# Reciprocal roots from two reciprocals, two first loads split, one result group moved to another engine

## The diff under test

Three things. `newton` becomes `inverse` (1/v, issued behind the variance) and `root_inverse` (half of 1/sd plus half of sd/v), for the degrees, the layer norms and the batch norms. The first load of four matrices becomes W and the other three, and the load of the first group becomes its first batch and its other three, with a semaphore for each. Result group 13 is scaled by ScalarE in place of VectorE, and VectorE takes the statistics of groups 14 and 15 without a scaling between them.

```diff
-        first_in, mats_in, vecs_in = sem("first_in"), sem("mats_in"), sem("vecs_in")
+        first_in, graph_in, mats_in, vecs_in = sem("first_in"), sem("graph_in"), sem("mats_in"), sem("vecs_in")
+        x_first = sem("x_first")
         lw_in = [sem("lw_in0"), sem("lw_in1")]
 ...
         LAST_LN = ((0, range(2)), (0, range(2, Q)), (1, range(Q)), (2, range(Q)), (3, range(2)), (3, range(2, Q)))
-        DVE_LAST = (11, 13, 15)
+        DVE_LAST = (11, 15)
 ...
         def _(sp):
-            sp.dma_start(mats[:, 0:NFIRST * P], mats_d[:, 0:NFIRST * P]).then_inc(first_in, 16)
+            sp.dma_start(mats[:, 0:P], mats_d[:, 0:P]).then_inc(first_in, 16)
+            sp.dma_start(mats[:, P:NFIRST * P], mats_d[:, P:NFIRST * P]).then_inc(graph_in, 16)
 ...
-            def data_stationary(q, data, moving, done):
+            def data_stationary(q, data, moving, done, rest_in=None):
                 for k in range(GB):
+                    if k and rest_in:
+                        pe.wait_ge(rest_in, 16)
                     last = nc.tensor.matmul(bank[q][:, k * P:(k + 1) * P], data[:, q, k * P:(k + 1) * P],
 ...
                 for q in range(Q):
-                    pe.wait_ge(x_in[q], r * 16 + 16)
+                    if r or q:
+                        pe.wait_ge(x_in[q], r * 16 + 16)
+                    else:
+                        pe.wait_ge(x_first, 16)
                     if r:
                         pe.wait_ge(g_lo_ready, (r - 1) * Q + q + 1)
-                    data_stationary(q, xt_in, wg0, xw_done)
+                    data_stationary(q, xt_in, wg0, xw_done, None if r or q else x_in[0])
                 if r:
                     one_step((r - 1) * Q + 2)
+                else:
+                    pe.wait_ge(graph_in, 16)
                 for q in range(Q):
 ...
         def _(act):
-            act.dma_start(xt_in[:, 0, :].rearrange("p (b s) -> p b s", b=GB), xT_d[:, 0:GB, :]).then_inc(x_in[0], 16)
+            act.dma_start(xt_in[:, 0, 0:P], xT_d[:, 0, :]).then_inc(x_first, 16)
+            act.dma_start(xt_in[:, 0, P:].rearrange("p (b s) -> p b s", b=GB - 1), xT_d[:, 1:GB, :]).then_inc(x_in[0], 16)
             act.wait_ge(deg_ready, 1)
 ...
             scale_group(4, 0)
+            scale_group(4, 1)
             last_root(5)
 ...
-            def newton(st, v, sd, r, t):
 ...
+            def inverse(st, v, t):
 ...
+                st.then(V.reciprocal(t, v))
 ...
+            def root_inverse(st, sd, r, t):
 ...
+                st.settle()
                 st.then(V.reciprocal(r, sd))
+                st.then(V.scalar_tensor_tensor(out=t, in0=t, scalar=0.5, in1=sd, op0=ALU.mult, op1=ALU.mult))
                 st.settle()
-                st.then(V.scalar_tensor_tensor(out=t, in0=r, scalar=-0.5, in1=r, op0=ALU.mult, op1=ALU.mult))
-                st.settle()
-                st.then(V.tensor_tensor(t, t, v, ALU.mult))
-                st.settle()
-                st.then(V.scalar_tensor_tensor(out=r, in0=t, scalar=1.5, in1=r, op0=ALU.add, op1=ALU.mult))
+                st.then(V.scalar_tensor_tensor(out=r, in0=r, scalar=0.5, in1=t, op0=ALU.mult, op1=ALU.add))
                 st.settle()
 ...
             def degree_roots(st):
+                dve.wait_ge(deg_ready, 1)
+                inverse(st, dsm[:, 3:4], dsm[:, 6:7])
                 dve.wait_ge(deg_root, 1)
-                newton(st, dsm[:, 3:4], dsm[:, 4:5], dsm[:, 5:6], dsm[:, 6:7])
+                root_inverse(st, dsm[:, 4:5], dsm[:, 5:6], dsm[:, 6:7])
                 st.then(V.memset(anorm[:, :], 0.0))
 ...
-            dve.wait_ge(first_in, 16)
+            dve.wait_ge(graph_in, 16)
             degrees(set_up)
 ...
-            def ln_variance(st, half, var_sem):
+            def ln_variance(st, half, var_sem, count):
                 me, qe, mo, qo = (lnst[:, half, :, k] for k in (1, 2, 4, 5))
 ...
                 st.then(V.tensor_tensor(msum, me, mo, ALU.add))
+                dve.wait_ge(var_sem, count)
+                inverse(st, v, t)
 ...
                 dve.wait_ge(sd_sem, count)
-                newton(st, v, sd, r, t)
+                root_inverse(st, sd, r, t)
                 V.scalar_tensor_tensor(out=nm, in0=msum, scalar=-0.5, in1=r, op0=ALU.mult,
 ...
                     raw_stats(6, 7)
-                    ln_variance(ln, 1, ln_var)
+                    ln_variance(ln, 1, ln_var, 2)
                     normalise(0, 3)
 ...
                     raw_stats(3)
-                    ln_variance(ln, 0, ln_var)
+                    ln_variance(ln, 0, ln_var, 1)
                 elif (s, k) == (1, FIRST_P4 + 5):
 ...
                         group_stats(behind[q])
-                ln_variance(ln, r % 2, ln_var)
+                ln_variance(ln, r % 2, ln_var, r + 1)
                 dve.wait_ge(x1_act, 2 * (r - 1))
 ...
                 bst.then(V.tensor_scalar(neg, mean, -1.0, None, ALU.mult))
+                dve.wait_ge(bn_var, count)
+                inverse(bst, v, t)
                 dve.wait_ge(bn_sd, count)
-                newton(bst, v, sd, r, t)
+                root_inverse(bst, sd, r, t)
                 bst.then(V.tensor_tensor(scale, r, vecs[:, g0:g0 + n], ALU.mult))
 ...
                                        op1=ALU.add).then_inc(ln2_var, 1)
+                dve.wait_ge(ln2_var, u + 1)
+                inverse(ln2, v, lnsm[:, r % 2, 3, own])
 ...
                 own = slice(qs.start * GB, qs.stop * GB)
-                t, f, v, sd = (lnsm[:, r % 2, k, own] for k in (3, 4, 5, 6))
+                t, f, sd = (lnsm[:, r % 2, k, own] for k in (3, 4, 6))
                 dve.wait_ge(ln2_sd, u + 1)
 ...
                     dve.wait_ge(*normalised(r - 2, Q - 1))
+                ln2.settle()
                 ln2.then(V.reciprocal(f, sd))
+                ln2.then(V.scalar_tensor_tensor(out=t, in0=t, scalar=0.5, in1=sd, op0=ALU.mult, op1=ALU.mult))
                 ln2.settle()
-                ln2.then(V.scalar_tensor_tensor(out=t, in0=f, scalar=-0.5, in1=f, op0=ALU.mult, op1=ALU.mult))
-                ln2.settle()
-                ln2.then(V.tensor_tensor(t, t, v, ALU.mult))
-                ln2.settle()
-                V.scalar_tensor_tensor(out=f, in0=t, scalar=1.5, in1=f, op0=ALU.add,
-                                       op1=ALU.mult).then_inc(ln2_ready, 1)
+                V.scalar_tensor_tensor(out=f, in0=f, scalar=0.5, in1=t, op0=ALU.mult,
+                                       op1=ALU.add).then_inc(ln2_ready, 1)
 ...
             last_factor(4)
-            last_stats(5, 2)
-            scale_group(4, 1)
-            last_stats(5, 3)
+            last_stats(5, 2, 3)
             last_variance(5)
```

## The program it belongs to

```python
B, T, D = 64, 128, 128
def block0(x):                                # graph network, then LSTMs over windows of 1 to 4
    h = relu(einsum('ts,bsh->bth', adj, x @ Wg0 + bg0))
    h = relu(einsum('ts,bsh->bth', adj, h @ Wg1 + bg1))
    for p in range(1, 5):                     # last state of each window of p positions
        h = h.at[:, idx(p), :].set(lstm_last(Wih[p-1], Whh[p-1], bih[p-1], bhh[p-1], windows(h, p)))
    return h
def block1(x):                                # normalised graph, two batch norms over all rows
    An = adj + eye
    dinv = rsqrt(An.sum(0) + An.sum(1) - diagonal(An))
    agg = einsum('nm,bmd->bnd', An * dinv[:, None] * dinv[None, :], x)
    h = relu(batchnorm(agg.reshape(-1, D) @ W1.T + b1, g1, be1))
    return batchnorm(h @ W2.T + b2, g2, be2)
x = layernorm(x + block0(x))                  # (x - mean) / sqrt(var + 1e-5), last axis
x = layernorm(x + block1(x))
```

## The kernel as it stood

| | us |
|---|---|
| median of 3 executions | 434.18 (433.85 to 434.44) |
| the profiled execution, its own time | 434.64 |
| its span in the profile | 432.7 |

### One profiled run, no edit

How to read it: one execution, slowest core, us unless ns; L and a number is a source line. 1 busy time by engine, 2 the same in 40 slices (tenths; PEclk the granted TensorE clock), 3 DMA queues, 4 the chain that set the end, 5 groups by cost and what they waited for, 6 DMA issues and landing times.

```text
span 432.7 us, 5715 instructions
## 1 busy us (share of the span) xinstructions
PE 412.6 (95%) x2082; PEld 328.6 (76%) x2082; DVE 333.4 (77%) x720; ACT 293.3 (68%) x530; POOL 22.1 (5%) x32
## 2 busy tenths in 40 slices
PE   8999999998999999999999999989999999999892
PEld 8999998975878788999998888778766753444771
DVE  4577778677778779677787788888799777688986
ACT  1466666676768766686766755568987895991574
POOL 2820000000000000000000000000000000000700
PEclk9999999999999999999999999999999999999997
DMA  8220200009000000000000000000000000000045
GB/s 320 108 98 1 98 2 0 2 0 362 27 0 2 0 1 2 0 2 0 0 2 0 2 0 0 2 1 0 2 0 2 1 2 0 0 0 0 23 173 194
DMA packets 5642, 15.44 MB, mean 36 GB/s; under 512 B 752, under 2 KB 752, under 8 KB 5232
## 3 DMA queue, kind: packets, MB, share of 16 engines
q1 hardware_dynamic: 5472, 14.83, 9.0%
q10 hardware_dynamic: 144, 0.26, 0.2%
HBM read 10.90 MB, written 4.19 MB: 35 GB/s over the span
## 4 chain that ended last, share of the span: by engine, by line
PE 66%; DVE 20%; ACT 10%; issue 2%; DMA 1%; DVEq 0%; ACTq 0%
PE bank L387 14%; PE bank L391 13%; PE bank L395 13%; PE bank L388 13%; PE bank L585 6%; PE bank L523 3%; ACT x L787 2%; DVE x_res L971 2%; DVE hbuf L950 2%; DVE lnst L1131 2%; ACT gg L674 1%; DVE cell L937 1%; DVE gi L935 1%; DVE st L1054 1%; PE bank L504 1%
## 5 line engine op out<-in xcount | busy, mean ns | idle before, releaser
L387 PE MATMUL bank<-h_hi,lw_lo 128*128 128x512 f32 (+1 forms) x182 | 70.9, 389 | 2.7 <-ACT x L678 1.7
L388 PE MATMUL bank<-h_hi,lw_hi 128*128 128x512 f32 (+1 forms) x182 | 70.7, 388 | 0.0
L391 PE MATMUL bank<-h_lo,lw_hi 128*128 128x512 f32 (+1 forms) x182 | 70.6, 388 | 0.0
L674 ACT ACTIVATE gg<-cell 128x512 f32<-128x512 f32 (+1 forms) x50 | 30.7, 613 | 54.0 <-DVE cell L937 40.3
L387 PE MATMUL bank<-hs_hi,lw_lo 128*128 128x512 f32 (+1 forms) x128 | 49.6, 387 | 1.2 <-DVE hs_hi L963 1.2
L613 ACT ACTIVATE gi<-bank,lbias 128x512 f32<-128x512 f32 (+1 forms) x66 | 44.1, 667 | 7.9 <-PE bank L391 6.3
L391 PE MATMUL bank<-hs_lo,lw_hi 128*128 128x512 f32 (+1 forms) x128 | 49.3, 385 | 0.0
L388 PE MATMUL bank<-hs_hi,lw_hi 128*128 128x512 f32 (+1 forms) x128 | 48.9, 382 | 0.0
L613 ACT ACTIVATE go<-bank,lbias 128x512 f32<-128x512 f32 (+1 forms) x66 | 44.6, 676 | 0.0
L613 ACT ACTIVATE gg<-bank,lbias 128x512 f32<-128x512 f32 (+1 forms) x66 | 44.4, 672 | 0.0
L387 PEld LDWEIGHTS bank<-h_hi,lw_lo 128*128 128x128 f32 x182 | 34.2, 188 | 10.4 <-ACT x L678 1.8
(11 more groups left out here) (125 smaller groups left out, 768.9 us busy)
## 6 DMA issues: line engine op xcount, KB each, us to landing
x_res<-xs_dram SPq DMA_DIRECT2D x2, 2048.0 KB, 9.5
out_dram<-x SPq DMA_DIRECT2D x16, 256.0 KB, 2.0
xt_in<-xT_dram SPq DMA_DIRECT2D x15, 256.0 KB, 3.7
lw_raw<-lw_dram SPq DMA_DIRECT2D x1, 1536.0 KB, 8.2
mats<-mats_dram SPq DMA_DIRECT2D x1, 384.0 KB, 5.1
xt_in<-xT_dram ACTq DMA_DIRECT2D x1, 256.0 KB, 3.9
mats<-mats_dram SPq DMA_DIRECT2D x1, 256.0 KB, 3.7
lw_raw<-lw_dram SPq DMA_DIRECT2D x1, 256.0 KB, 4.9
```

What stands on the lines that cost most here:

```text
L387: nc.tensor.matmul(out, lw_lo[:, wk, cols], hi, start=start, stop=False)
L388: nc.tensor.matmul(out, lw_hi[:, wk, cols], hi, start=False, stop=False)
L391: return nc.tensor.matmul(out, lw_hi[:, wk, cols], lo, start=False, stop=stop)
L674: nc.scalar.activation(gg[:, s, 0:n], cell[:, s, 0:n], ACT.Tanh).then_inc(w.tanh_ready, 1)
```

## Measured

The edit saved 0.95% of the run time.

| | before | after |
|---|---|---|
| median, us | 434.31 (433.85 to 434.90, 4 runs) | 430.35 (430.07 to 430.48, 4 runs) |
| ratio after/before | | 0.9905 (0.9891 to 0.9918) |
| span of the profiled execution, us | 432.7 | 428.7 |
| TensorE busy, us | 412.6 | 412.4 |
| VectorE busy, us | 333.4 | 331.0 |

The kernel is faster by 0.95%, about 4.1 us. No engine's busy time fell by more than 2.4 us (VectorE's): what went is steps of the chain, each a short operation and the wait behind it, and such time is found in the chain of waits and not in the busy shares.

A forecast was written before the change was run, and what follows sets the result against it. A chain through TensorE, after 398 us through ScalarE's scaling and VectorE's statistics and factors, was taken to set the end. Terms 2.5 + 0.5 + 0.5 + 0.1 = 3.6 us gave 430.6 us, range 429.7 to 431.9.

The forecast's parts named there:

- A plain root: Eight roots on the chain outside GpSimd's stretch (one layer norm, two batch norms, five in the tail): 0.31 us each, 2.5 us.
- The root beside GpSimd: First root of the tail: one operation of 0.7 us less, minus 0.2 us for a reciprocal ahead of the statistics, 0.5 us.
- The moved group: Second-last group: last variance 0.59 us earlier, but ScalarE scales two groups before the last root, until 427.31; about 0.5 us.
- The start: Smaller first loads let TensorE begin earlier, but the remaining loads each come behind another issue of 0.4 us; 0.1 us counted.
- The bound of 0.34 us: Start: warm-up products run until 4.41 us, first real one begins at 4.75, so smaller loads bring at most 0.34 us.
- The strongest way to the other side: Loads land over 1 us later, TensorE idles and clocks lower, its sums bound the tail; gain given back, about 435 us.

## Looking back

### Why the prediction was right, and where its terms were off

The prediction was 430.6 us, 3.6 us less; measured were 430.35 us, 4.0 us less than 434.31. The main cause is the shorter chain behind each square root (v is the variance, sd its root; ten roots lie on the chain, two of layer norms, two of batch norms and six in the tail), two steps that wait for each other in place of four: with the new form of the roots alone, loads and result groups as before, the kernel takes 0.9921 of the time before, 3.4 of the 4.1 us that the ratio of the whole change gives. The moved result group alone gives 0.9986, 0.6 us. The split loads alone give 0.9999, nothing. The three add up to the whole within their intervals. The sum came out near partly by luck: in the traces the terms it had too small (0.30 us beside GpSimd, 0.28 for a root not counted, 0.1 for the moved group) outweigh those it had too large (0.13 us on the eight roots, 0.1 at the start), which leaves 4.05 us against 3.6.

- *A plain root, one away from GpSimd's work, saves 0.31 us, eight of them 2.5 us.* Right: those eight gained 2.37 us in the traces (0.06 to 0.40 each). The size came from the kernel before, by timing two operations issued back to back and a third behind them as a stand-in for the new form (0.47 us against 0.81 for four dependent ones); the new factor took 0.44 us. The two numbers differ by 0.34 us, and the prediction took 0.31 without a word on the difference. The price of one dependent step is about 0.2 us (0.17 to 0.18 us of the operation and 0.02 us of wait), whatever it computes on 128x8 numbers. The Trainium skill ("VectorE: DVE Perf Modes", section on the TRN2 errata) says that the latency of SBUF is exposed between instructions and that many small tiles pay it each; the trace agrees, with 0.16 us for a product or sum of this form on 128x1 numbers, 0.17 on 128x8 and 0.17 to 0.18 on 128x16.
- *The spread within the eight.* Where ScalarE reaches the root late, behind its scaling, the reciprocal of v is long done and the root saves 0.40 and 0.38 us (roots 4 and 5 of the tail). Where the root is taken right behind the variance, the reciprocal of v runs beside it, but VectorE starts on the reciprocal of sd 0.31 us behind the start of ScalarE's root, where it was 0.24 us before (last root of the tail), and the saving is 0.3 us. At root 2 of the tail, where VectorE took statistics while ScalarE finished its scaling, the reciprocal of v ahead of them moves their end and the saving is 0.32 us. At the layer norm near 333 us only 0.06 us was saved: the product starts 0.13 us behind the end of the reciprocal with nothing in the profile to wait for, and it did so with the roots alone too (0.15 us). Its reason stays open; with the reciprocal of v behind the root the gap is not there.
- *The root beside GpSimd saves 0.5 us.* Mis-sized: 0.80 us. The prediction took off one contended operation of 0.7 us and charged 0.2 us for a reciprocal ahead of the statistics. That charge doesn't exist here: VectorE's two-input operations end together with GpSimd's, one every 0.75 us, so the time from the variance to the factor is a whole number of these, three (2.25 us) where there were four (3.03 us), and it is the same 2.25 us with the reciprocal of v moved behind the square root. So about one of GpSimd's operations is saved, 0.78 us from the variance to the factor and 0.80 us by the start of the scaling behind it.
- *A root that was not counted.* The prediction counted one layer norm, and the chain of the kernel before has two, near 321 and near 333 us; the one near 321 gave 0.28 us.
- *The moved group saves 0.5 us.* Right, with 0.6 us measured alone: as forecast, the last root then waits for ScalarE's two scalings, and it was taken at 427.18 us where 427.31 had been forecast. It needs both halves: VectorE is free 0.6 us earlier, and ScalarE's second group just fits beside the statistics (in the changed kernel the scaling ends at 424.16 us and the variance at 424.04). With less idle time of ScalarE there the move would give less; that wasn't tested. The stores are no limit: the span ends 2.7 us behind the end of the last scaling in the kernel before (432.7 and 430.03) and in the changed one (428.7 and 425.99).
- *The start gives 0.1 us.* No gain shown: 0.9999 (0.9987 to 1.0011) with the loads split alone; 0.1 us is 0.02% and can't be told from nothing by this. The bound of 0.34 us, from the warm-up products' end at 4.41 us, was wrong: the first product starts 0.55 us earlier, at 4.20. But the next ones don't keep the lead. With the loads alone TensorE waits for the rest of group 0 until 4.92 us, and in all three traces with split loads the first products start 0.21 us apart, against 0.11 later. In the profiled executions the second phase of products began at 8.95 us with all the changes, at 9.43 with the loads alone and at 9.12 with the reciprocal of v behind the root (which has the split loads too); with whole loads it began at 9.23 in the kernel before, at 8.42 with the roots alone and at 8.54 with the moved group alone. So whole loads alone scatter by 0.8 us, more than the split could bring, and two of the three kernels with whole loads, but none of the three with split loads, ran at the full pace from their third product on. Whether the early start itself brings the slow pace can't be told from three traces each, and was not tested.
- *What became of the lead at the start.* The lead of 0.28 us of the changed kernel at 9 us was gone by 317 us, lost between 196 and 241 us in a stretch where TensorE is busy all the time; with the roots alone, loads whole, the lead fell in that stretch by the same 0.4 us, and with 1/v behind the root by none. So it isn't the split loads that lose it; what does stays open.
- *The strongest way to the other side* (late loads, an idle TensorE, and a tail bound by TensorE's sums) had its first part in small, in two of three traces: with split loads TensorE waited for the rest of group 0 until 4.92 and 5.20 us, which the earlier beginning about pays back. The tail didn't become bound by TensorE: no work of TensorE stands in the changed kernel's chain behind 401.2 us.

That the overlap of 1/v with the square root matters was tested: with it behind the root, 1.4 of the 4.1 us are given back (1.54 by the traces). No operation is saved by the new form, which has four as the Newton step has. What remains of the gain, 2.51 us in that kernel's trace, is the root beside GpSimd (0.80), the moved group (about 0.6) and, for the other nine roots together, about 1.1 us from two reciprocals that don't wait for each other.

### What to carry to other kernels

In a tail of tiny dependent operations count the steps that wait for each other, about 0.2 us each here, and not the operations: a formula with two independent parts, one of which can be made while another engine still takes the root, beat one of as many operations that stand all in a row. Such a part pays where the engine would otherwise idle before it goes on: put ahead of the statistics it gained 0.19 us at the second root of the tail, where VectorE had 0.25 us of idle time behind them, and nothing at the first, where GpSimd's operations set the pace. Moving a piece of work to another engine pays up to the idle time of that engine at that place, and an earlier first operation at the start gave nothing that could be measured here, where what follows it came late or ran slowly.

### What the runs showed of the hardware

A two-input operation of VectorE can be held by GpSimd until the end of GpSimd's instruction. For the degrees' root, the timeline of the changed kernel shows:

```profile
9.85 1.27 POOL L364 TENSOR_TENSOR lw_lo<-lw_raw,lw_hi 128x512 fp32r<-128x512 f32 x1
10.01 0.16 DVE L831 RECIPROCAL dsm<-dsm 128x1 f32<-128x1 f32 x1
...
10.09 1.04 DVE L832 SCALAR_TENSOR_TENSOR dsm<-dsm 128x1 f32<-128x1 f32 x1
11.17 0.16 DVE L834 SCALAR_TENSOR_TENSOR dsm<-dsm 128x1 f32<-128x1 f32 x1
```

The product (L832) of one number per partition takes 1.04 us and ends at 11.13, with GpSimd's operation (11.12); the reciprocal beside it, with one input, takes its usual 0.16 us, and the same kind of operation afterwards 0.16. The Trainium skill ("SBUF — State Buffer", section "SBUF: two separate sides") has it that VectorE and GpSimd take a shared pair of ports as an exclusive lock for a whole instruction, for VectorE operations with two SBUF inputs too when GpSimd's operation reads SBUF; these rows agree. The degrees' root isn't on the chain, so it cost nothing here.

At the first root of the tail such operations stand in the chain. The timeline of the changed kernel:

```profile
405.13 0.76 POOL L376 TENSOR_SCALAR outT<-outT,bnsm 128x512 f32<-128x512 f32 x1
405.62 0.31 DVE L1176 SCALAR_TENSOR_TENSOR lnsm<-lnsm 128x8 f32<-128x8 f32 x1
405.88 0.76 POOL L376 TENSOR_SCALAR outT<-outT,bnsm 128x512 f32<-128x512 f32 x1
405.96 0.69 DVE L1178 SCALAR_TENSOR_TENSOR lnsm<-lnsm 128x8 f32<-128x8 f32 x1
```

The product (L1176) ends at 405.93 and GpSimd's operation beside it at 405.89; the sum (L1178) at 406.65 and 406.64. How long such an operation takes, 0.31 or 0.69 us, is how far off the end of GpSimd's was when it came. Not every one is held: L1160, with two inputs, issued without a wait behind a held one, took its usual 0.16 us.

TensorE's first products on loaded data ran at half their later pace for a while in some executions: 6 and 9 products in the stretches of one microsecond from 5 and from 6 us of the kernel before, against 11 and 12 with the roots alone, though both kernels have the same loads. The granted clock is shown as 1.00 (2.4 GHz) in all of these stretches. The windows of the kernel before (us, PE busy (x), PEld, DVE, ACT, POOL, clock, DMA share, GB/s), then those of the kernel with the roots alone:

```profile
5.00:6.00 1.00, 1.00 (x6) 1.00 (x7) 0.93 (x4) 0.00 (x0) 0.00 (x0) 1.00 1.07 396
6.00:7.00 1.00, 1.00 (x9) 1.00 (x8) 0.59 (x4) 0.20 (x1) 0.00 (x0) 1.00 1.02 372
```

```profile
5.00:6.00 1.00, 1.00 (x11) 1.00 (x11) 0.93 (x4) 0.00 (x0) 0.00 (x0) 1.00 0.99 348
6.00:7.00 1.00, 1.00 (x12) 1.00 (x11) 0.97 (x5) 0.20 (x1) 0.00 (x0) 1.00 1.01 353
```

What slowed the products wasn't settled. Between these two executions it makes 0.81 us at the start of the second phase of products (9.23 and 8.42), of which 0.60 were left at 317.3 us: one profiled execution against another can be off by that much, which is why the gains above are taken stage by stage behind 317.3 us.
